# Graph attention and an LSTM on one core: weights centred in place of rows normalised, indices ahead of the comparison, transposes between projections, x fetched during the recurrence

**Profiler page.** The page is one execution under the profiler, slowest core; times in us unless marked ns, Lnnn a source line. Parts: engine busy times, 40 slices in busy tenths (PEclk is TensorE's granted clock), DMA queues, the critical chain, the costliest instruction groups (busy, mean ns, idle before and its releaser), DMA issues. The chain is left out here.

```text
span 951.4 us, 31682 instructions
## 1 busy us (share of the span) xinstructions
PE 726.1 (76%) x10801; PEld 632.3 (66%) x10801; DVE 718.8 (76%) x2235; ACT 541.3 (57%) x1498; POOL 408.0 (43%) x442
## 2 busy tenths in 40 slices
PE   3662158877667878678887678865799999999976
PEld 2442146666556667556666566755789999999956
DVE  5661577888768888688897887862578888888877
ACT  2342234446446445465444655535578888888892
POOL 2006777777777777777777777300000000000000
PEclk9785578989889998798898987999799999999989
DMA  9546455655655555555565555313300000000004
GB/s 241 164 136 138 106 138 142 148 149 142 148 135 149 147 150 143 138 143 150 144 148 147 145 150 146 96 51 91 58 4 2 0 0 1 3 0 0 0 3 135
DMA packets 78356, 98.30 MB, mean 103 GB/s; under 512 B 23138, under 2 KB 64929, under 8 KB 78241
## 3 DMA queue, kind: packets, MB, share of 16 engines
q0 software_dynamic: 19968, 56.26, 23.7%
q1 hardware_dynamic: 53718, 36.51, 14.9%
q10 hardware_dynamic: 4556, 4.30, 1.6%
HBM read 79.53 MB, written 17.49 MB: 102 GB/s over the span
## 5 line engine op out<-in xcount | busy, mean ns | idle before, releaser
L515 POOL DMA_INDIRECT work<-node_table,src_p x416 | 400.2, 962 | 198.5 <-issue 125.5
L771 PE MATMUL bank<-work 128*128 128x260 f32 x832 | 239.4, 443 | 20.7 <-DVE work L1021 17.6
L1511 PE MATMUL bank<-h,w 128*128 128x62 f16 (+2 forms) x7296 | 231.4, 193 | 14.8 <-issue 12.7
L1511 PEld LDWEIGHTS bank<-h,w 128*128 128x128 f16 x7296 | 227.8, 98 | 18.6 <-issue 16.5
L771 PEld LDWEIGHTS bank<-work 128*128 128x128 f32 x832 | 175.3, 219 | 59.9 <-DVE work L1021 27.9
L1495 POOL MEMSET arena<- 128x2 f32 x1 | 0.1, 102 | 255.6 <-DVE arena L1794 255.6
L795 PE MATMUL bank<-yT,wihT 128*128 128x125 f32 x832 | 106.2, 282 | 4.1 <-ACT yT L628 4.1
L623 ACT ACTIVATE work<-work,prob_a 128x65 f32<-128x65 f32 x416 | 102.5, 370 | 1.4 <-issue 1.4
L795 PEld LDWEIGHTS bank<-yT,wihT 128*128 128x128 f32 x832 | 98.3, 194 | 5.6 <-issue 4.7
L1021 DVE TENSOR_TENSOR work<-work,bank 128x1040 f32<-128x1040 f32 x78 | 97.7, 1254 | 1.4 <-ACT bank L614 1.4
L610 ACT ACTIVATE shrink<-dm 128x4 f32<-128x4 f32 x26 | 5.3, 205 | 147.9 <-DVE acc L1028 131.3
(11 more groups left out here) (238 smaller groups left out, 1056.8 us busy)
## 6 DMA issues: line engine op xcount, KB each, us to landing
work<-node_table,src_p POOLq DMA_INDIRECT x416
done_acc<-node_acc SPq DMA_DIRECT2D x27, 127.0 KB
acc<-node_acc SPq DMA_DIRECT2D x26, 130.0 KB
node_acc<-acc SPq DMA_DIRECT2D x26, 130.0 KB
xf<-in_x SPq DMA_DIRECT2D x27, 125.0 KB
x_new<-xf SPq DMA_DIRECT2D x27, 125.0 KB
node_table<-arena SPq DMA_DIRECT2D x5, 577.5 KB
node_acc<-arena SPq DMA_DIRECT2D x5, 568.8 KB
```

Source lines behind the costliest of these rows:

```text
L515: pool.indirect_dma_start(out=gath[t][:, i, :], out_offset=None, in_=table, in_offset=bass.IndirectOffsetOnAxis(src_p[t][:, i:i + 1], 0)). ...
L771: last = pe.matmul(agg_p, onehot[:, i, :], gath[m % 3][:, i, 0:MSG], start=(i == 0), stop=(i == TILES - 1))
L1511: last = pe.matmul(dest[:, s - slots[0], ca:cb], w16[:, wpart, kk, 128 * m:128 * m + 128], h16[q][:, part, kk, ca:cb], start=False, stop=f ...
```

**Old kernel.**

| what | value |
|---|---|
| median of three runs | 948.52 us (944.19 to 949.37) |
| the profiled execution | 953.26 us, span 951.4 us |
| busy over the span | PE 726.1, DVE 718.8, ACT 541.3, POOL 408.0 us |
| preparation, 0 to 75.1 us | rows' products 30.8 us and transpositions 11.1 us on PE, normalising 14.3 us on ACT |
| gathers, 75.1 to 605.4 us (530.3 us) | POOL busy 400.2, DVE 410.5, PE 383.6, ACT 257.6 us |
| end of attention, 605.4 to 656.9 us (51.5 us) | PE busy 36.8, DVE 28.2, ACT 26.1 us |
| start of the LSTM, 656.9 to 677.0 us (20.1 us) | 243 matmuls, granted clock 0.76, DMA share 0.83 |
| LSTM, 677.0 to 908.7 us (231.7 us) | 7055 matmuls, PE busy 222.2 us, DMA share 0.01 |
| output, 908.7 to 951.4 us (42.7 us) | PE busy 35.5, DVE 32.1, ACT 25.2 us |

**Task.**

```python
# x: 3125 x 256; 53125 edges (src, dst), sorted by dst; 4 heads of 64
def gnn(x, src, dst, W, att_src, att_dst, bias):
    h = (x @ W).reshape(N, 4, 64)
    a_src = einsum('nhd,hd->nh', h, att_src)
    a_dst = einsum('nhd,hd->nh', h, att_dst)
    e = leaky_relu(a_src[src] + a_dst[dst], 0.2)
    e = exp(e - segment_max(e, dst)[dst])
    alpha = e / segment_sum(e, dst)[dst]
    return segment_sum(alpha[:, :, None] * h[src], dst).reshape(N, 256) + bias

def ffn(x, W_ih, W_hh, b_ih, b_hh, W_lin, b_lin, fw_att, bw_att):
    y = lstm(x)                       # 3125 steps in a row, hidden 256
    g = argmax(y @ W_lin.T + b_lin)   # 0 or 1 for each step
    w = g * y
    inc = cumsum(w); prefix = inc - w; suffix = inc[-1] - inc
    return 2 * y + prefix * fw_att + suffix * bw_att

x = x + gnn(layernorm(x), ...)
x = x + ffn(layernorm(x), ...)
```

**Patch.** The projection works on x itself: a LayerNorm's mean is removed from the weights (each column of W loses its mean over the inputs), and the reciprocal deviation scales the product when it is copied out of PSUM, values on VectorE, logits on ScalarE. The normalised copy and its shift are gone; x is transposed four blocks ahead of its product. The attention vectors come as single rows that a product with ones spreads. Unit 0's edges are loaded before the unit table is known (their offset is 0), the edges and LSTM weights are loaded later, the last table store is issued by ScalarE, and the accumulator stores of the last two blocks of five wait for the whole table. In each step SyncE loads edges before it stores finished nodes, and TensorE and VectorE turn the source indices before the destinations' comparison. At the end of the attention phase two buffers for the transposed rows are used, and the transpositions stand between the projections; a sigmoid on one value precedes them. In the LSTM step 0 makes no products with the zero state, GpSimd clears the state, and x_new is loaded block by block during the steps. The first logits are made before the chunks' agreement is checked, and five terms, not eight, stand ahead of the outputs.

```diff
+                sp.dma_start(att[:, 0, :], att_src.rearrange("h d -> (h d)").rearrange("(o n) -> o n", o=1)).then_inc(att_in, 16)
+                sp.dma_start(att[:, 1, :], att_dst.rearrange("h d -> (h d)").rearrange("(o n) -> o n", o=1)).then_inc(att_in, 16)
+                sp.dma_start(gw[:, :, 0:D], gnn_w.rearrange("(a p) n -> p a n", p=128)).then_inc(w_in, 16)
                 for b in range(BATCHES):
                     for lo, hi in PARTS:
                         sp.dma_start(xs[lo:hi, XB * b:XB * b + XB, :], x_rows[lo:hi, XB * b:XB * b + XB, :]).then_inc(x_in[b], 16)
-                    if b == 0:
+                    if b == 2:
...
+                sp.dma_start(stage_w[0], w_ih.rearrange("(m p) d -> p m d", p=128)).then_inc(lw_in, 16)
+                sp.dma_start(stage_w[1], w_hh.rearrange("(m p) d -> p m d", p=128)).then_inc(lw_in, 16)
+
                 a_rows = node_acc[0:N, :].rearrange("(w p) r -> p w r", p=WIN)
                 s_rows = node_state[0:N, :].rearrange("(w p) r -> p w r", p=WIN)
 
-                def rows_out(b):
-
-                    sp.wait_ge(rows_ready, b + 1)
-                    for lo, hi in PARTS:
-                        sp.dma_start(t_rows[lo:hi, XB * b:XB * b + XB, :], rows_h[lo:hi, XB * b:XB * b + XB, :]).then_inc(table_out, 16)
+                def table_out_of(b):
+
+                    sp.wait_ge(h_copied, XB * b + XB)
+                    sp.wait_ge(a_rows_ready, b + 1)
+                    table_store(sp, b)
+
+                def sums_out_of(b):
...
+                    edges(i + 3, m + 3)
+                    numbers(i + 3, m + 3)
                     if m > 0:
                         fin_store(i - 1, (m + 5) % 2)
-                    edges(i + 3, m + 3)
-                    numbers(i + 3, m + 3)
                     fin_load(i, m)
                     state_out(i + 1, m + 1)
                     state_in(i + 2, m + 2)
...
-                rows_out(0)
-                rows_out(1)
+                table_out_of(0)
+                sp.wait_ge(edges_out, 96)
+                edges(0, 0)
+                sums_out_of(0)
+                for b in range(1, 3):
+                    table_out_of(b)
+                    sums_out_of(b)
+                table_out_of(3)
                 sp.wait_ge(units_done, 1)
-                sp.wait_ge(edges_out, 96)
                 sp.wait_ge(ids_out, 16)
-                edges(0, 0)
                 numbers(0, 0)
                 edges(1, 1)
                 numbers(1, 1)
-                rows_out(2)
-                rows_out(3)
-                rows_out(4)
+
+                sp.wait_ge(table_out, 32 * BATCHES)
+                sums_out_of(3)
+                sums_out_of(4)
                 states_out()
                 edges(2, 2)
                 numbers(2, 2)
...
-                def deviation(b):
-                    act.wait_ge(var_ready, b + 1)
-                    act.activation(rstd1[:, XB * b:XB * b + XB], tmp[:, 0, XB * b:XB * b + XB], ACT.Sqrt).then_inc(sd_ready, 1)
-
-                def normalise(w):
-                    act.wait_ge(norm_ready, w // XB + 1)
-                    if w >= 5:
-                        act.wait_ge(ynt_psum, w - 4)
-                    act.activation(yn[:, w % 5, :], xs[:, w, :], ACT.Identity, bias=shift[:, w:w + 1],
-                                   scale=rstd1[:, w:w + 1]).then_inc(yn_ready, 1)
+                def deviation(b, b1):
+                    act.wait_ge(var_ready, b1)
+                    act.activation(rstd1[:, XB * b:XB * b1], tmp[:, 0, XB * b:XB * b1], ACT.Sqrt).then_inc(sd_ready, b1 - b)
 
                 def transposed(w):
-                    act.wait_ge(ynt_psum, w + 1)
-                    if w >= 5:
-                        act.wait_ge(h_psum, w - 4)
-                    act.activation(ynT[:, w % 5, :, :], ynT_p[w % 2], ACT.Copy).then_inc(ynt_ready, 1)
-
-                deviation(0)
-                for w in range(3):
-                    normalise(w)
-                act.dma_start(stage_w[0], w_ih.rearrange("(m p) d -> p m d", p=128)).then_inc(lw_in, 16)
-                act.dma_start(stage_w[1], w_hh.rearrange("(m p) d -> p m d", p=128)).then_inc(lw_in, 16)
-                transposed(0)
-                normalise(3)
-                transposed(1)
-                normalise(4)
-                for w in range(2, 5):
+                    act.wait_ge(xt_psum, w + 1)
+                    if w > LEAD:
+                        act.wait_ge(h_psum, w - LEAD)
+                    act.activation(xT[:, w % (LEAD + 1), :, :], xT_p[w % 2], ACT.Copy).then_inc(xt_ready, 1)
+
+                def attention(w):
+
+                    act.wait_ge(h_copied, w + 1)
+                    act.activation(a_pair[:, w, :], h_p[w % 4][:, D:D + 2 * HEADS], ACT.Copy, scale=rstd1[:, w:w + 1]).then_inc(a_scaled, 1)
+                    if w % XB == XB - 1:
+                        act.wait_ge(a_scaled, w + 1)
+                        act.activation(rows_h[:, w - XB + 1:w + 1, MSG:ROW], a_pair[:, w - XB + 1:w + 1, 0:HEADS], ACT.Copy).then_inc(a_rows_ready, 1)
+
+                act.wait_ge(const_done, 1)
+                act.activation(ident_h[:, :], ident[:, :], ACT.Copy).then_inc(ident_ready, 1)
+                for w in range(LEAD):
                     transposed(w)
-                deviation(1)
-                deviation(2)
-                for w in range(5, 8):
-                    normalise(w)
-                for w in range(5, NW):
-                    if w == 8:
-                        deviation(3)
-                        deviation(4)
-                    if w + 3 < NW:
-                        normalise(w + 3)
-                    transposed(w)
-
+                deviation(0, 1)
+                for w in range(NW):
+                    if w + LEAD < NW:
+                        transposed(w + LEAD)
+                    attention(w)
+                    if w == 4:
+                        deviation(1, 3)
+                    if w == 14:
+                        deviation(3, 5)
+                act.wait_ge(a_rows_ready, BATCHES)
+                table_store(act, BATCHES - 1)
                 act.sem_inc(proj_done, 8)
...
+                def end_turned(j, slot):
+
+                    act.wait_ge(yT_psum, j + 2)
+                    act.sem_inc(waited, 1)
+                    act.wait_ge(proj_psum, 2 * j)
+                    act.activation(yT_end[slot][:, :, :], yT_end_p, ACT.Copy).then_inc(yT_ready, 1)
...
-                    for j in range(3):
-                        fin_turned(i - 1 + j, True)
-                        fin_projected(i - 1 + j, 0)
-                        fin_projected(i - 1 + j, 1)
-                    fin_turned(u + 1, True)
+
+                    act.activation(table_1[:, :], ident[0:1, 0:1], ACT.Sigmoid)
+                    end_turned(i - 1, 0)
+                    end_turned(i, 1)
+                    fin_projected(i - 1, 0)
+                    fin_projected(i - 1, 1)
+                    end_turned(u, 0)
+                    fin_projected(i, 0)
+                    fin_projected(i, 1)
+                    fin_projected(u, 0)
+                    end_turned(u + 1, 1)
+                    fin_projected(u, 1)
                     last_projected(u + 1)
...
+                def index(u, m, k=0, in_step=False):
                     q = m % 2
                     pe.wait_ge(edges_in[q], 96 * turns(k, m, 2))
                     after(pe, idx_ready, u)
-                    after(pe, oh_ready, u)
+                    if in_step:
+
+                        pe.wait_ge(oh_ready, u - 1)
+                        pe.sem_inc(waited, 1)
...
+                    fin_turn(i - 1, True)
+                    fin_project(i - 1, 0, 0)
+                    fin_turn(i, True)
+                    fin_project(i - 1, 1, 0)
+                    fin_project(i, 0, 1)
+                    fin_turn(u, True)
+                    fin_project(i, 1, 1)
+                    fin_project(u, 0, 0)
+                    fin_project(u, 1, 0)
                     fin_turn(u + 1, True)
                     last_project(u + 1)
...
+                def turn_x(w):
+                    if w % XB == 0:
+                        pe.wait_ge(x_in[w // XB], 32)
+                    if w >= 2:
+                        pe.wait_ge(xt_ready, w - 1)
+                    for a in range(2):
+                        last = pe.transpose(xT_p[w % 2][:, a, :], xs[:, w, 128 * a:128 * a + 128], ident[0:WIN, 0:WIN])
+                    last.then_inc(xt_psum, 1)
+
+                def project(w):
+
+                    pe.wait_ge(xt_ready, w + 1)
+                    if w >= 4:
+                        pe.wait_ge(a_scaled, w - 3)
+                    for a in range(2):
+                        last = pe.matmul(h_p[w % 4], xT[:, w % (LEAD + 1), a, :], gw[:, a, :], start=(a == 0), stop=(a == 1))
+                    last.then_inc(h_psum, 1)
+                for w in range(LEAD):
+                    turn_x(w)
...
```

(101 more changed lines are left out.)

**Predicted.** The prediction took GpSimd's row gathers to bound the attention loop, so that its start counts. Its terms, 20 - 3 + 2 + 4 + 6 + 3 + 2 = 34 us, gave 914.5 us, range 902 to 928.

**After the run.** The edit saved 2.8% of the run time.

The kernel takes 921.87 us (median of four, 920.79 to 923.21) against 948.94 us for the kernel before (median of four, 944.19 to 953.51, in the same sessions): 0.9716 of the time, 95% interval 0.9666 to 0.9765. That is 27.1 us less; 34 were forecast, and the time lies inside the range. The two profiled executions have spans of 951.4 and 919.0 us, 32.4 us apart: the one before lay 4.3 us over its median, the one after 1.1 under.

A forecast was written before the change was run, and what follows sets the result against it.

The forecast's parts named there:

- The attention loop is bound by GpSimd, so only its start counts: Attention loop: 416 row gathers of 947 ns on GpSimd hold it, other engines have slack, so the stage keeps 530.3 us.
- First gather at 55 us, 20 us gained, less 3 for work of unit 0 that lags: Preparation: faster rows and table stores first start the gathers 20 us earlier; 3 taken back for unit 0 and weight preparation.
- 6 us for the fetch of x: LSTM's first 20.1 us: fetching x during the steps, not whole at the start, should give 6 us.
- 3 us for skipping step 0's products: LSTM start: skipping the products of step 0 should give another 3 us.
- 2 us for indices ready earlier: Attention loop: gathers wait 4.4 us for indices; having these ready earlier should gain 2 us.
- The danger that the forecast named: Attention loop: VectorE waits for edge loads, 2 us in each of 26 units, ending at 985.5 us; chance of slower 0.02.
- 4 us at the end of the attention phase: End of attention, 51.5 us long: 3 us by projections not waiting for each copy, 1 by the table load made ahead.
- 2 us in the output: Last 42.7 us: earlier first logits and three terms fewer ahead of the output give 2 us, VectorE being nearly full.

**Why the prediction was right in sum and off in its terms.**

The kernel became 27.1 us faster (948.94 to 921.87 us); 34 were forecast, with a range that holds the result. **The main cause is that the gathers start 18.6 us earlier, at 56.5 us and not 75.1, and keep their pace; the second is that the LSTM's stage takes 235.1 us and not 249.1, most of it because x is no longer fetched at its start.** The other parts together moved the profiled span by 0.2 us. That the sum came near is in part luck: against the forecast the LSTM gave 5.0 us more and the start 1.6 more, the loop 4.9 less, the output 1.8 less and the end of the attention phase 1.5 less.

- **The attention loop is bound by GpSimd, so only its start counts: right.** The 416 gathers have a median of 949 ns after and 947 before, and 0.3 us between them. They took 532.1 us from first to last against 529.2, so that an earlier start is worth nearly its whole length.
- **First gather at 55 us, 20 us gained, less 3 for work of unit 0 that lags: right but for 1.4 us in size.** It came at 56.5 us. The deduction was not needed: the first sum of the accumulator came at 114.3 us against 133.0, earlier by the same 18.7 us, and no gather waited for a buffer then.
- **What makes the start earlier.** The rows were complete 10.9 us earlier. With the unit table put back into their middle the first gather came 3.5 us later (60.0 us), and TensorE waited 3.63 us and then ran its products at 1.97 us for four where it had 1.06. The rest, some 7 us, was not run apart. The forecast put it on ScalarE, which no longer normalises (14.3 us of work before), so that TensorE would become the limit. TensorE did (busy 32.8 of the 38.5 us from its first row product to the last rows, before 35.7 of 47.1), but it waited for ScalarE nearly as long as before (4.7 us against 5.1); its first product came 2.2 us earlier, and its granted clock was 0.96 and not 0.89. How the 7 us divide over the normalising, the earlier transpositions and the LSTM weights loaded later is open. The other 7.7 us lie between the last rows and the first gather. Table stores put ahead of the accumulator's in the kernel before moved the gather by 5.9 us, to 69.2. With all stores on SyncE again, in the kernel after, it came at 62.6 us, since that engine reached the last store 6.4 us later, behind other issues; the landing was no slower (5.3 us against 5.5). Kernels with the same rows and stores differ by 3 us in their first gather (54.6 to 57.6 us), so each of these sizes is good to some 3 us. The Trainium skill, "DMA: Bandwidth & Descriptors", section "Issuing engines are not separate DMA queues", says that issuing from several engines only saves the sequencer's time to initiate a transfer, usually small beside the transfer; the trace agrees on what is saved, but here it was not small: in the kernel before, the issue of three pairs of stores held the last one back by 6.0 us, and from that last issue to the first gather it was 7.4 us.
- **6 us for the fetch of x: right in mechanism, and the loss varies.** The stalls of 5.07 and 4.91 us in the first steps, with a DMA share of 0.83, were the fetch. Spread over the steps in the kernel before, with the products of step 0 kept, it let the LSTM take 237.8 us and not 249.1: 11.3 us. Put back whole in the kernel after it cost 3.8 us in the profiled execution and 8 us by the middle of three executions. The forecast read a loss of 12 us in the stage's first 20 and gave 6 of them to the fetch without a reason for the half; with the fetch spread, waits of 0.6 us at most were left in those steps. The time behind the stalls came back too: 124 products took 5.62 us behind the first of them, 3.85 without, which is the clock at its lower level (1.2 GHz) part of the way (granted 0.61 from 666 to 672 us, and 1.00 behind the first steps with the fetch spread). But the loss differs between executions: with the fetch whole, the kernel before with only its loop reordered took 242.2 us for the LSTM, 4.4 more than 237.8. So the 11.3 us are the largest of three values, and 6 lies among them. What TensorE waited for was instructions: all 21 of its waits over 0.5 us without a semaphore in the LSTM of the ten kernels ended 1.3 to 1.6 us after a 16 KB packet of instructions had been loaded, and the first such packet came 7.4 us after the first bank with the fetch whole and 2.5 with it spread.
- **3 us for skipping step 0's products: right.** The stage took 235.1 us where the kernel before with x spread had 237.8, 2.7 us less; it was not undone alone.
- **2 us for indices ready earlier: wrong in sign, and small.** With the new order of a step the gathers took 2.8 us longer in the kernel before (532.0 against 529.2) and 2.7 in the kernel after (532.1 against 529.4 with the old order put back). VectorE waited 37.2 us in 18 steps for TensorE's turned maxima (31.1 us in 17 steps with the old order put back, 24.8 in 16 in the kernel before). A step that had lost 4 us at the end of a loop iteration was once followed by one of 18 us, and now by one of at least 20. The total does not show it: the kernel before with the new order took 950.08 us against 949.94, interval 0.9980 to 1.0023, which leaves room for no more than 1.9 us of gain or 2.2 us of loss. The danger that the forecast named, that VectorE would wait for edge loads 2 us in each unit (52 us), did not come: the trace of the kernel after shows no such wait, and the stretch grew by a twentieth of that. What VectorE waits for is TensorE, whose clock is granted lower over the loop (0.81 against 0.86; with the old order put back into the kernel after it was 0.87 from 100 to 580 us, and with the new order in the kernel before 0.82). That this wait makes the loop longer is not shown: with the indices late but the edges first it was 31.9 us, as with the old order, and yet the gathers took 538.1. Why the clock is lower is open too.
- **4 us at the end of the attention phase: right in direction.** From the last gather to the LSTM's first bank it is 49.4 us against 51.9, 2.5 us less. Neither part was undone alone; with only the loop reordered, the kernel before still had 52.1.
- **2 us in the output: wrong, it was 0.2.** The forecast took VectorE to be nearly full there; it was busy 32.1 of the 42.7 us, and TensorE 35.5. The masks no longer wait for TensorE one by one, but the first logits on TensorE, four passes of some 1 us each at the lower clock, now stand ahead of the check of the chunks' agreement, whose flag every engine waits for. It is copied 6.2 us after the last h, before 3.8. With the check put first again, the first mask began 7.8 us after the last h and not 10.2, and the stage took 44.9 us where the six kernels with the logits first took 45.7 to 46.5. VectorE also pauses 3.76 us behind the flag where it paused 1.28. All ten kernels fall in line: the kernel before and the two built on it pause 1.28 us, the kernel after and the six built on it 3.7 to 4.4, the one with the check first included. Three packets of instructions are loaded inside the longer pause of the kernel after and none inside the shorter one, so it fits a wait for instructions; no run moved the code to show it.

Sum by the profiled pair: 18.6 - 2.9 + 2.5 + 14.0 + 0.2 = 32.4 us; by the medians 27.1, since the profiled execution before lay 4.3 us above its median and the one after 1.1 below.

**What to carry to other kernels.**

Where one engine's queue of gathers sets a stage, what is worth having is its first issue: follow the last transfer ahead of it back to the engine that issues it, and count that engine's other issues in front of it before counting bytes. A bulk fetch whose data is needed late should not stand at the start of a stage whose instructions are still being loaded: spread it over the steps. And work put ahead of a check that all engines wait for, to use an idle engine, must end before the check could have begun.

**What was not expected of the hardware.**

- A fetch of 3.2 MB at the head of a stage stopped TensorE for 4 to 5 us at a time with no semaphore in its way (5.07 and 4.91 us at a DMA share of 0.83, 4.25 us at 0.84), and with the fetch spread the waits in the first steps were 0.8 us at most. The profile calls them issue; each ended 1.4 to 1.5 us after a 16 KB packet of the instruction queue, which came late beside the fetch's packets.
- A pair of table stores, of 112 and 13 partitions with five blocks each, takes its issuing engine 0.8 to 4.3 us in the ten kernels, and the first gather, which waited for the last of them, came 5.2 to 7.9 us after its issue.
